# Row 0's state chain re-banked and re-ordered, inverse rows merged, one wait moved: a hybrid attention and mixture-of-experts kernel on eight cores

## The chip, the cores and the metric

The kernel runs on the 8 NeuronCores of one Trainium2 chip, each with its own two batch rows and no exchange between them. The metric is device microseconds of the slowest core; three runs of the kernel before gave 689.79, 688.76 and 687.88, median 688.76.

## What is computed

Input x is (16, 512, 256); core n takes rows 2n and 2n+1, called row 0 and row 1 here. Four residual layers follow: an RWKV-like linear attention (layer A), a mixture-of-experts FFN (16 routed experts, 4 chosen, 2 shared), a delta-rule attention (layer B), and the same FFN again. The change bears mostly on layer B:

```python
def step(S, inp):
    qt, kt, vt, bt = inp
    Sk = jnp.einsum('bhk,bhkv->bhv', kt, S)
    S = S + jnp.einsum('bh,bhk,bhv->bhkv', bt, kt, vt - Sk)
    ot = jnp.einsum('bhk,bhkv->bhv', qt, S)
    return (S, ot)
...
return (o - mu) / jnp.sqrt(var + 1e-05) * ln_w + ln_b
```

There are 8 heads of 32 channels and 512 tokens a row. The kernel works in chunks of 32 tokens: within a chunk a triangular system is inverted, and between chunks only the state S is carried.

## The kernel before

**Two blocks.** Block 1 (to about 290 us) holds layer A for both rows and FFN "fa" of row 0. Block 2 holds FFN "fb" three times (run 0: row 1's first FFN; run 1: row 0's second; run 2: row 1's second) and layer B of both rows. In each block every engine has its own instruction list, and all lists follow one hand-written order of steps, SCHEDULE_1 and SCHEDULE_2: a word such as `update.0.3` calls the function `update(0, 3)` of each engine that has one, and `+3` emits three pieces of the FFN run in progress (gate and up products in 512 columns, down products). Engines meet only through semaphores; within an engine the list is strictly in order, so a step that waits holds all that stands behind it.

**Layer B of a row.** `project`, `turn` and `pairs` (four tiles of 128 tokens) make q, k, v and the products inside chunks. `pairs` stores its result through a DRAM scratch and loads it as `problems` (MAT) with one problem a partition. `invert.row.r.step` (r = 1 to 15) on VectorE makes row r of two 16 x 16 triangular inverses, the diagonal blocks of a 32 x 32 one: step 0 multiplies (L1734), step 1 reduces (L1737), each once per block, so two instructions a step. `cross` (L1753 to L1765) fills the off-diagonal block. The inverses go through DRAM to the tile `solved`, and `apply` makes from them the solved values (UT) and keys (KBT).

**The state chain.** Steps g = 0 to 15, tile i = g // 4, chunk c = g % 4. For each step: TensorE multiplies the keys with S into bank KS, on top of the solved values (`key_state`, L1568), and the queries with S into bank OB (`query`, L1585); ScalarE copies the chunk out as vp (L1672); TensorE makes the state product in bank SP (`update`, L1601); VectorE masks it to the new S, tile d_s (L1783). In the text "S of step g" is that last instruction. Beside it, `solved_values` (L1554) puts the next tile's solved values in KS after the state product of c = 3, once all of the tile's copies are done; `values` (L1591) adds the products inside a chunk to OB, for step g between the pieces of step g + 1, and for c = 3 all at once in `update`. ScalarE then copies the tile's outputs out of OB (L1677, L1678, in its `update` of c = 3) and only then may the next tile's first query write OB (wait on os). `finish.row.i.part` normalises these outputs and adds them to X: part 0 statistics (L1792 to L1794) and a root on GpSimd, parts 1 and 2 four passes, part 3 the statistics for the FFN's norm, part 4 its normalisation.

**Order around the change.** Row 0's chain runs after FFN run 0 with row 1's projections, pairs and inverses between its steps; no FFN pieces stand in it. Row 1's chain runs between pieces of FFN run 1. Three of the eight PSUM banks form the ring for layer work (KS, OB and SP are the same three), three serve the FFN's gate, up and small products, and YA and YB hold the FFN's sums, unused while row 0's chain runs.

**Head of block 1.** SyncE issues x of row 0, constants, seven small loads for the mix (ld_mix), three loads `ld_proj` (WR of 1 MB, LNA, CC16), then the gate and up weights of 2.3 MB each. ScalarE waits for ld_proj before anything else, warms its table (L1026), copies the transposed input (L938), and goes on with tanh of the mix (L942), squares of the gate weights (L910, squares.0), tanh of dt (L951), the decay rates (L967), squares of the up weights. On VectorE `decay_weights` ends with L1113. TensorE transposes the input in L747; its first mix product is L755.

Of the kernel before, what the change touches and what calls it, by code (L numbers as in the profile page):

```python
# [54 lines left out]
    turn.0.1 +1 pairs.0.0 +1 project.0.2 +1 pairs.0.1 +2 weigh.0 turn.0.2 project.0.3 parts.0 +2 pairs.0.2 turn.0.3  # L55
    +4 pairs.0.3 +6 invert.0.1.0 +3 invert.0.1.1 invert.0.2.0 +1 invert.0.2.1 +1 invert.0.3.0 +3 invert.0.3.1
    invert.0.4.0 invert.0.4.1 invert.0.5.0 invert.0.5.1 +1 invert.0.6.0 +1 invert.0.6.1 +1 invert.0.7.0 invert.0.7.1
    +2 invert.0.8.0 +2 invert.0.8.1 +2 invert.0.9.0 +2 invert.0.9.1 +1 invert.0.10.0 +2 invert.0.10.1 invert.0.11.0
    +2 invert.0.11.1 +2 invert.0.12.0 +1 invert.0.12.1 +3 invert.0.13.0 +1 invert.0.13.1 +2 invert.0.14.0 +2
    invert.0.14.1 invert.0.15.0 +3 invert.0.15.1 +4 cross.0.0.0 +2 cross.0.0.1 +3 cross.0.1.0 cross.0.1.1 +4  # L60
    cross.0.2.0 +2 cross.0.2.1 +3 cross.0.3.0 +4 cross.0.3.1 +1 cross.0.4.0 cross.0.4.1 cross.0.5.0 +2 cross.0.5.1
    +3 cross.0.6.0 +6 cross.0.6.1 +1 cross.0.7.0 +6 cross.0.7.1 +7 ffn_out.0 norm_x2.1 apply.0.0 apply.0.1
    project_in.1 key_state.0.0 project.1.0 update.0.0 project.1.1 key_state.0.1 turn.1.0 update.0.1 project.1.2
    key_state.0.2 pairs.1.0 turn.1.1 update.0.2 project.1.3 pairs.1.1 key_state.0.3 turn.1.2 update.0.3
    key_state.0.4 finish.0.0.0 update.0.4 pairs.1.2 key_state.0.5 finish.0.0.1 turn.1.3 update.0.5 key_state.0.6
    finish.0.0.2 update.0.6 finish.0.0.3 pairs.1.3 key_state.0.7 update.0.7 finish.0.0.4 key_state.0.8 finish.0.1.0
    update.0.8 finish.0.1.1 key_state.0.9 finish.0.1.2 update.0.9 invert.1.1.0 invert.1.1.1 invert.1.2.0
    finish.0.1.3 invert.1.2.1 key_state.0.10 invert.1.3.0 invert.1.3.1 invert.1.4.0 update.0.10 invert.1.4.1
    invert.1.5.0 invert.1.5.1 invert.1.6.0 invert.1.6.1 invert.1.7.0 invert.1.7.1 finish.0.1.4 invert.1.8.0
    invert.1.8.1 invert.1.9.0 key_state.0.11 invert.1.9.1 finish.0.2.0 invert.1.10.0 update.0.11 invert.1.10.1  # L70
    invert.1.11.0 invert.1.11.1 invert.1.12.0 key_state.0.12 update.0.12 key_state.0.13 invert.1.12.1 finish.0.2.1
    invert.1.13.0 finish.0.2.2 finish.0.2.3 invert.1.13.1 update.0.13 invert.1.14.0 invert.1.14.1 invert.1.15.0
    invert.1.15.1 key_state.0.14 update.0.14 cross.1.0.0 key_state.0.15 finish.0.2.4 cross.1.0.1 cross.1.1.0
    finish.0.3.0 cross.1.1.1 cross.1.2.0 finish.0.3.1 cross.1.2.1 cross.1.3.0 cross.1.3.1 finish.0.3.2 update.0.15
    cross.1.4.0 finish.0.3.3 cross.1.4.1 finish.0.3.4 cross.1.5.0 cross.1.5.1 cross.1.6.0 cross.1.6.1 cross.1.7.0
    ffn_turn.1 route.1 cross.1.7.1 rank_groups.1 +7 rank_experts.1 apply.1.0 apply.1.1 +1 weigh.1 +2 key_state.1.0
# [90 lines left out]
def hybrid_layers(nc, x, maa, maa_w1, maa_w2, decay_w1, decay_w2, time_decay, u_col, w_rkvo, ln_a,  # L167
# [10 lines left out]
    with ctx:  # L178
# [405 lines left out]
        with ExitStack() as stack:  # L584
# [99 lines left out]
            with nc.Block() as block:  # L684
# [221 lines left out]
                def _(act):  # L906
# [452 lines left out]
        with ExitStack() as stack:  # L1359
# [72 lines left out]
            with nc.Block() as block:  # L1432
# [45 lines left out]
                def _(pe):  # L1478
# [117 lines left out]
                    def update(row, g):  # L1596
# [10 lines left out]
                        if c == 3:  # L1607
                            values(row, g, (0, DH))
# [336 lines left out]
```

## Time and profile before

| | |
|---|---|
| median of three runs | 688.76 us |
| the profiled execution | 687.59 us |
| its slowest core's span (core 7) | 685.8 us |
| spans of the eight cores | 678.2 to 685.8 us |
| TensorE matmul / VectorE / ScalarE / GpSimd busy, core 7 | 582.7 / 435.5 / 248.6 / 247.9 us |

Busy time is a mean over stages with different limits; stages are told apart by windows of time on one core. Times in rows are microseconds from the first instruction of the core. An fp32 matmul shows as two records.

### The profile page before, as it was taken

What the parts mean: (1) busy time and instruction counts of PE and PEld (TensorE: products, weight loads), DVE (VectorE), ACT (ScalarE), POOL (GpSimd) and SP (SyncE); (2) the same over time, 40 slices, a digit from 0 to 9 for tenths busy, and PEclk for the clock granted to TensorE, in tenths of its full rate; (3) what the DMA queues carried; (4) which work ended last, traced back from release to release, by engine and by line L of the source; (5) the groups of instructions that cost most, each with busy time, mean ns of one, the idle gap of its engine ahead of it and who ended that gap; (6) DMA issues with size and microseconds to landing.
All of it is one profiled execution on the core that took longest, in us unless ns stands there. A gap on an engine that the chain in (4) does not pass through costs nothing.

```text
span 685.8 us, 11448 instructions; the slowest of 8 cores (678.2 to 685.8 us)
## 1 busy us (share of the span) xinstructions
PE 582.7 (85%) x4526; PEld 364.0 (53%) x4526; DVE 435.5 (64%) x882; ACT 248.6 (36%) x509; POOL 247.9 (36%) x221
## 2 busy tenths in 40 slices
PE   1788886987899999887989979875589999989996
PEld 0264442764556666554546556654356666645654
DVE  3545579987957766565569974469963566763433
ACT  0348832416243323244623315621123333323332
POOL 1052498525344323237642325631011223222232
PEclk9788878987789999989999999995599999999999
DMA  7700013000031122020422130110023111013220
GB/s 223 236 1 0 1 36 103 3 0 1 1 78 33 32 43 66 2 92 9 101 95 63 46 63 2 24 41 1 30 33 101 41 48 46 17 43 114 62 61 32
DMA packets 35783, 34.71 MB, mean 51 GB/s; under 512 B 19601, under 2 KB 25810, under 8 KB 35218
## 3 DMA queue, kind: packets, MB, share of 16 engines
q1 hardware_dynamic: 35730, 33.98, 18.1%
q8 instruction: 36, 0.59, 0.4%
q14 instruction: 17, 0.14, 0.1%
HBM read 30.69 MB, written 3.28 MB: 50 GB/s over the span
## 4 chain that ended last, share of the span: by engine, by line
PE 34%; DVE 8%; POOL 5%; DMA 4%; ACT 3%; issue 2%; SPq 1%; POOLq 0%; DVEq 0%
PE bank L347 15%; PE bank L384 8%; PE bank L1601 2%; PE bank L1544 2%; POOL ss L1825 1%; PE bank L1591 1%; PE bank L1496 1%; POOL fb_hp L467 1%; DMA solved<-t_scratch 1%; POOL solved L1842 1%; PE bank L1526 1%; PE bank L1568 1%; DVE fb_h L563 1%; DVE q L1762 1%; DMA t_scratch<-inverses 1%
## 5 line engine op out<-in xcount | busy, mean ns | idle before, releaser
L467 POOL TENSOR_TENSOR fb_hp<-fb_h,fb_hp 128x512 f16<-128x512 f32 x54 | 64.6, 1196 | 161.7 <-ACT fb_hp L456 161.7
L384 PE MATMUL bank<-WD,fb_hp 128*128 128x256 f16 x648 | 81.8, 277 | 6.3 <-POOL fb_hp L467 6.3
L384 PEld LDWEIGHTS bank<-WD,fb_hp 128*128 128x128 f16 x648 | 62.6, 99 | 27.7 <-POOL fb_hp L467 11.9
L554 DVE TENSOR_TENSOR fb_th<-fb_th,fb_spread 128x512 f32<-128x512 f32 x48 | 36.4, 759 | 60.1 <-ACT fb_th L448 48.5
L456 ACT CAST fb_hp<-fb_h 128x512 f16<-128x512 f32 x54 | 33.4, 618 | 85.2 <-DVE fb_h L563 85.1
L347 PE MATMUL bank<-fb_xt,WU 128*128 128x512 f16 x216 | 55.0, 386 | 2.4 <-DVE fb_h L563 2.4
L347 PE MATMUL bank<-fb_xt,WG 128*128 128x512 f16 x216 | 56.0, 390 | 0.1
L448 ACT ACTIVATE fb_th<-bank,FS 128x512 f32<-128x512 f32 x54 | 37.1, 687 | 45.7 <-PE bank L347 45.6
L563 DVE SCALAR_TENSOR_TENSOR fb_h<-bank,FU,fb_th 128x512 f32<-128x512 f32 x54 | 40.5, 749 | 9.9 <-PE bank L347 5.1
L467 POOL TENSOR_TENSOR gate_down<-gate_down 128x512 f16<-128x512 f32 x18 | 21.4, 1187 | 53.6 <-ACT gate_down L456 53.6
L265 POOL TENSOR_TENSOR ve<-ve,consts 128x1 f32<-128x1 f32 (+1 forms) x20 | 16.0, 801 | 61.5 <-DVE ve L260 58.5
L347 PEld LDWEIGHTS bank<-fb_xt,WU 128*128 128x128 f16 x216 | 20.7, 99 | 27.1 <-DVE fb_h L563 3.9
L347 PEld LDWEIGHTS bank<-fb_xt,WG 128*128 128x128 f16 x216 | 20.9, 100 | 18.5 <-issue 2.8
L1269 POOL TENSOR_TENSOR wm<-we,consts 128x512 f32<-128x512 f32 x16 | 20.5, 1304 | 27.8 <-ACT we L967 27.7
L384 PE MATMUL bank<-WD,gate_down 128*128 128x256 f16 x216 | 27.7, 278 | 2.3 <-POOL gate_down L467 2.3
L1568 PE MATMUL bank<-d_s,kbT 128*32 128x128 f32 x128 | 22.4, 297 | 7.6 <-DVE d_s L1783 7.5
L347 PE MATMUL bank<-gate_down,WG 128*128 128x512 f16 x108 | 28.2, 393 | 0.2 <-DVE gate_down L484 0.2
L347 PE MATMUL bank<-gate_down,WU 128*128 128x512 f16 x108 | 28.1, 393 | 0.0
L347 PE MATMUL bank<-qT,WG 128*128 128x512 f16 x108 | 27.4, 391 | 0.0
L384 PEld LDWEIGHTS bank<-WD,gate_down 128*128 128x128 f16 x216 | 21.2, 100 | 11.0 <-POOL gate_down L467 4.5
L347 PE MATMUL bank<-qT,WU 128*128 128x512 f16 x108 | 26.2, 379 | 0.0
L1783 DVE TENSOR_TENSOR d_s<-bank,consts 128x256 f32<-128x256 f32 x30 | 12.7, 422 | 21.3 <-PE bank L1601 20.9
(322 smaller groups left out, 1270.9 us busy)
## 6 DMA issues: line engine op xcount, KB each, us to landing
fb_spread<-fb_weights SPq DMA_DIRECT2D x48, 256.0 KB, 3.3
up<-fa_weights SPq DMA_DIRECT2D x12, 256.0 KB, 4.0
gate_down<-in_gate SPq DMA_DIRECT2D x1, 2304.0 KB, 15.0
up<-in_up SPq DMA_DIRECT2D x1, 2304.0 KB, 21.9
gate_down<-in_down SPq DMA_DIRECT2D x1, 2304.0 KB, 12.7
X<-in_x SPq DMA_DIRECT2D x2, 512.0 KB, 14.0
WR<-in_w_rkvo SPq DMA_DIRECT2D x1, 1024.0 KB, 7.5
gate_down<-fa_weights SPq DMA_DIRECT2D x4, 256.0 KB, 4.0
```

The costliest lines, as they stand in the source:

```text
L265: pool.tensor_tensor(ve[row][:, a:b, 1], ve[row][:, a:b, 0], K32["nhalf"][:, 0:b - a], ALU.pow)\
L347: last = pe.matmul(bank[:, :], w[:, pw, a, e * EH:e * EH + EH], self.xt[k][:, px, a, :], start=a == 0 and n == 0, stop=a == NH - 1 and n == 2)
L384: last = pe.matmul((YA, YB)[t // 2][:, (t % 2) * C:(t % 2) * C + C], self.hp[:, e % 2, ph, t * P:t * P + P], WD[:, pw, e, :], start=e == 0 ...
L448: act.activation(self.th[:, :], GB[:, :], ACT.Silu, scale=FS[:, e:e + 1]).then_inc(self.s["tanh"], 1)
L456: act.copy(self.hp[:, e % 2, 0, :], self.h[:, :]).then_inc(self.s["hi"], 1)
L467: eng.tensor_tensor(self.hp[:, e % 2, 1, :], self.h[:, :], self.hp[:, e % 2, 0, :], ALU.subtract)\
L554: dve.tensor_tensor(th, th, self.spread[r % SLOTS], ALU.mult).then_inc(self.s["wd"], 1)
L563: dve.scalar_tensor_tensor(self.h[:, :], UBK[:, :], self.up_factor[:, e:e + 1], th, ALU.mult, ALU.mult).then_inc(self.s["h"], 1)
L1269: pool.tensor_tensor(WM[:, n, :].rearrange("p (h q) -> p h q", q=RQ), WE[row][:, i * RH + 8 * n:i * RH + 8 * n + 8].unsqueeze(2).to_broadc ...
L1544: last = pe.matmul(b[32 * (h % 4):32 * (h % 4) + 32, at:at + P], xs[:, 2 * n + j, 32 * h:32 * h + 32], TB[:, 2 * n + j, h, :], start=True, ...
L1568: last = pe.matmul(KS[rows, a * P:a * P + P], KBT[row][:, a, toks], S[:, a, :], start=False, stop=a == NH - 1)
L1601: last = pe.matmul(SP[:, a * P:a * P + P], KH[row][:, i, a * P:a * P + P], VP[:, c, a * P:a * P + P], start=g == 0 and a == 0, stop=True, ...
```

## The change

Five edits. (1) `solved_values` is issued one half at a time behind the state products of c = 1 and 2 of the tile before, for row 0 only. (2) Row 0's odd tiles use YB for the key-state products and YA for the outputs, so a tile waits for the tile two before it. (3) For row 0 half of `values` is issued behind the state product of its own step and half behind the next step's queries; the output copies of a tile are made by ScalarE after the first vp copy of the next tile, and in the order four `finish` parts move: 0.0.0, 0.1.0 and 1.2.0 behind the `update` they stood before, 0.2.0 behind that of the next step. (4) Each step of `invert` is one instruction over both blocks, through a four-dimensional view; MAT and INV grow by 32 elements. (5) ScalarE's wait for ld_proj moves from the head of its list to the first `turn_y`. Row 1's chain keeps its products and waits.

The words of SCHEDULE_2 before and after, where they differ:

```
before: key_state.0.4 finish.0.0.0 update.0.4
after:  key_state.0.4 update.0.4 finish.0.0.0
before: key_state.0.8 finish.0.1.0 update.0.8 finish.0.1.1 key_state.0.9 finish.0.1.2 update.0.9
after:  key_state.0.8 update.0.8 finish.0.1.0 finish.0.1.1 key_state.0.9 finish.0.1.2 update.0.9
before: invert.1.9.1 finish.0.2.0 invert.1.10.0 update.0.11 ... update.0.12 key_state.0.13 invert.1.12.1 finish.0.2.1
after:  invert.1.9.1 invert.1.10.0 update.0.11 ... update.0.12 finish.0.2.0 key_state.0.13 invert.1.12.1 finish.0.2.1
before: +3 finish.1.2.0 +1 update.1.12 +1
after:  +3 +1 update.1.12 finish.1.2.0 +1
```

```diff
                         b = late.wait_fill(act, ("yT", row, i))
+                        if row == 0 and i == 0:
+                            act.wait_ge(ld_proj, 3 * 16)
...
-                    act.wait_ge(ld_proj, 3 * 16)
                     act.wait_ge(warm, 1)
...
-            MAT, INV = t("problems", [P, DQ, DQ]), t("inverses", [P, DQ, DQ])
+            MAT_ALL, INV_ALL = (t(f"{name}", [P, 2 * DB * (DQ + 1)]) for name in ("problems", "inverses"))
+            MAT, INV = (both[:, 0:DQ * DQ].rearrange("p (a b) -> p a b", a=DQ) for both in (MAT_ALL, INV_ALL))
+            MAT_DIAG, INV_DIAG = (both[:, :].rearrange("p (b x) -> p b x", b=2)[:, :, 0:DB * DQ]
+                                  .rearrange("p b (i j) -> p b i j", i=DB) for both in (MAT_ALL, INV_ALL))
...
+            def states_of(row, i):
+                return (YB if row == 0 and i % 2 == 1 else KS)[:, 0:C]
+            def outputs_of(row, i):
+                return (YA if row == 0 and i % 2 == 1 else OB)[:, 0:C]
...
-                    def solved_values(row, i):
-                        if i >= 1:
-                            pe.wait_ge(D[row]["vs"], 4 * i)
+                    def solved_values(row, i, a):
+                        if i > 1 - row and a == 0:
+                            pe.wait_ge(D[row]["vs"], 4 * (i - 1 + row))
...
                                 last.then_inc(D[row]["ks"], 1)
+                            if row == 1 and c > 0:
+                                values(row, g - 1, (4 * a, 4 * a + 4))
                             query(row, g, a)
+                        if row == 0 and c > 0:
+                            values(row, g - 1, (4, 8))
...
-                        if c > 0:
-                            values(row, g - 1, (4 * a, 4 * a + 4))
-                        elif i > 0 and a == 0:
-                            pe.wait_ge(D[row]["os"], i)
+                        if i > 1 - row and (c, a) == (0, 0):
+                            pe.wait_ge(D[row]["os"], i - 1 + row)
...
                             last.then_inc(D[row]["up"], 1)
-                            if c == 3:
-                                solved_values(row, i + 1)
+                        if row == 0 and i + 1 < NT and c in (1, 2):
+                            solved_values(row, i + 1, c - 1)
+                        elif row == 1 and i + 1 < NT and c == 3:
+                            for a in range(NH):
+                                solved_values(row, i + 1, a)
                         if c == 3:
                             values(row, g, (0, DH))
+                        elif row == 0:
+                            values(row, g, (0, 4))
...
-                        act.copy(VP[rows, c, :], KS[rows, 0:C]).then_inc(D[row]["vs"], 1)
+                        act.copy(VP[rows, c, :], states_of(row, g // 4)[rows, :]).then_inc(D[row]["vs"], 1)
+                        if row == 0 and c == 0 and g > 0:
+                            copy_outputs(row, g // 4 - 1)
...
                     def update(row, g):
-                        if g % 4 == 3:
-                            act.wait_ge(D[row]["o"], g // 4 + 1)
...
+                        if g == DG - 1 or (row == 1 and g % 4 == 3):
+                            copy_outputs(row, g // 4)
...
-                        for b in range(2):
-                            at, tmp = slice(DB * b, DB * b + r), TMP_IN[:, b, 0:r, 0:r]
...
+                        tmp, shape = TMP_IN[:, :, 0:r, 0:r], [P, 2, r, r]
+                        if step == 0:
+                            dve.tensor_tensor(tmp, INV_DIAG[:, :, 0:r, 0:r],
+                                              MAT_DIAG[:, :, r, 0:r].unsqueeze(2).to_broadcast(shape), ALU.mult)\
+                               .then_inc(D[row]["mul"], 1)
+                        else:
+                            dve.tensor_reduce(INV_DIAG[:, :, 0:r, r], tmp, AX.X, ALU.add, negate=True)\
+                               .then_inc(D[row]["inv"], 1)
```

## Rows read from the trace of the kernel before

**Rows 1.** The page's first line: the profiled core's span and those of all.

```profile
span 685.8 us, 11448 instructions; the slowest of 8 cores (678.2 to 685.8 us)
```

**Rows 2.** Windows of core 7: busy us (instructions) of each engine, granted clock, DMA share.

```profile
450.00:460.00 10.00, 6.25 (x101) 4.49 (x96) 7.49 (x40) 2.19 (x6) 4.60 (x6) 0.98 0.18 58
460.00:480.00 20.00, 11.69 (x129) 8.68 (x128) 17.45 (x57) 2.92 (x8) 1.80 (x4) 0.50 0.00 1
...
515.00:610.00 95.00, 90.83 (x841) 58.69 (x841) 57.71 (x113) 30.78 (x59) 22.94 (x24) 0.98 0.15 46
```

**Rows 3.** Timeline of core 7's ScalarE: start us, us, instruction, [idle before, releaser].

```profile
17.26 0.20 ACT L1026 ACTIVATE warm<-warm 128x1 f32<-128x1 f32 x1 [15.06 <-DMA consts<-in_c]
...
37.17 0.22 ACT L967 ACTIVATE we<-bank 128x64 f32<-128x64 f32 x1 [4.93 <-PE bank L796]
```

**Rows 4.** The same for core 3's ScalarE.

```profile
13.98 0.20 ACT L1026 ACTIVATE warm<-warm 128x1 f32<-128x1 f32 x1 [11.78 <-DMA consts<-in_c]
...
36.01 0.22 ACT L967 ACTIVATE we<-bank 128x64 f32<-128x64 f32 x1 [4.93 <-PE bank L796]
```

**Rows 5.** Timelines of core 7 at the head: TensorE, then VectorE.

```profile
11.29 1.94 PE L747 MATMUL bank<-consts,N 128*128 128x128 f32 x8 [11.29 <-DVE N L272]
19.66 3.44 PE L755 MATMUL bank<-xf,W 128*128 128x512 f32 x4 [6.43 <-DVE xf L1132]
...
13.06 0.48 DVE L1113 TENSOR_SCALAR UB<-consts,UC 128x128 f32<-128x128 f32 x2
```

**Rows 6.** Timeline of core 0's ScalarE: squares.0.

```profile
23.94 4.14 ACT L910 ACTIVATE WD<-gate_down 128x2304 bf16<-128x2304 f32 x2 [1.00 <-DMA gate_down<-in_gate]
```

**Rows 7.** Instructions on tile problems (ns min/median/max); then VectorE's timeline in invert.1.

```profile
L1734 DVE TENSOR_TENSOR q<-inverses,problems x60: 150/224/1349, 347.5 to 473.4; 128x1 f32<-128x1 f32 x4, 128x4 f32<-128x4 f32 x4, 128x9 f32<-128x9 f32 x4, 128x16 f32<-128x16 f32 x4
L1753 DVE TENSOR_TENSOR q<-inverses,problems x8: 424/820/1215, 373.9 to 482.5; 128x1024 f32<-128x1024 f32 x2, 128x768 f32<-128x768 f32 x2, 128x512 f32<-128x512 f32 x2, 128x256 f32<-128x256 f32 x2
...
455.28 0.22 DVE L1734 TENSOR_TENSOR q<-inverses,problems 128x1 f32<-128x1 f32 x2
...
473.05 0.69 DVE L1734 TENSOR_TENSOR q<-inverses,problems 128x225 f32<-128x225 f32 x2
```

**Rows 8.** VectorE's timeline, core 7: S after steps 7, 8, 9.

```profile
449.08 0.42 DVE L1783 TENSOR_TENSOR d_s<-bank,consts 128x256 f32<-128x256 f32 x1 [0.68 <-PE bank L1601]
...
452.57 0.42 DVE L1783 TENSOR_TENSOR d_s<-bank,consts 128x256 f32<-128x256 f32 x1 [0.81 <-PE bank L1601]
...
454.94 0.42 DVE L1783 TENSOR_TENSOR d_s<-bank,consts 128x256 f32<-128x256 f32 x1
```

**Rows 9.** The chain that ended last: start us, us, what; two tile ends.

```profile
438.23 0.37 ACT N L1677
...
439.49 0.37 ACT vp L1672
...
449.04 0.45 PE bank L1554 x4
449.49 0.53 PE bank L1591 x13
...
450.95 0.30 PE bank L1585
```

**Rows 10.** Instructions on tile problems: its load.

```profile
L1452 SPq DMA_DIRECT2D problems<-a_scratch x2: 337/337/337, 344.1 to 451.0; - x2
...
DMA to landing us min/median/max: 3.2/3.3/3.3
```

**Rows 11.** VectorE's timeline, core 7: tile 2's outputs, S after steps 11, 12, 14.

```profile
462.78 0.43 DVE L1792 BATCH_NORM_STATS2 ost<-N 128x6 f32<-128x256 f32 x1 [0.76 <-ACT N L1678]
...
463.87 0.42 DVE L1783 TENSOR_TENSOR d_s<-bank,consts 128x256 f32<-128x256 f32 x1
...
467.12 0.42 DVE L1783 TENSOR_TENSOR d_s<-bank,consts 128x256 f32<-128x256 f32 x1 [0.92 <-PE bank L1601]
...
474.64 0.42 DVE L1783 TENSOR_TENSOR d_s<-bank,consts 128x256 f32<-128x256 f32 x1 [0.19 <-PE bank L1601]
```

More of the change, by code:

```diff
@@ L59 @@
[L59 to L63, printed above, removed]
@@ L79 @@
[L79 to L82 removed]
+    turn.0.1 +1 pairs.0.0 +1 project.0.2 +1 pairs.0.1 +2 weigh.0 turn.0.2 project.0.3 parts.0 +2 pairs.0.2 turn.0.3 +4
@@ L83 @@
+    +1 finish.1.2.1 +2 key_state.1.13 finish.1.2.2 +2 update.1.13 +1 key_state.1.14 +1 update.1.14 +1 key_state.1.15 +1
     finish.1.2.3 finish.1.2.4 +1 update.1.15 +2 finish.1.3.0 +3 finish.1.3.1 finish.1.3.2 +5 finish.1.3.3 +1
@@ L1547, in apply @@
                             last.then_inc(late.filled, 1)
-                    def solved_values(row, i):
-                        if i >= 1:
-                            pe.wait_ge(D[row]["vs"], 4 * i)
-                        for a in range(NH):
-                            pe.matmul(KS[:, a * P:a * P + P], UT[row][:, a, i * P:i * P + P], ident[:, :],
-                                      start=a == 0, stop=False)
+                    def solved_values(row, i, a):
+                        if i > 1 - row and a == 0:
+                            pe.wait_ge(D[row]["vs"], 4 * (i - 1 + row))
+                        pe.matmul(states_of(row, i)[:, a * P:a * P + P], UT[row][:, a, i * P:i * P + P], ident[:, :],
+                                  start=a == 0, stop=False, skip_group_check=True)
                     def key_state(row, g):
-                        rows, toks = slice(32 * (g % 4), 32 * (g % 4) + 32), slice(g * 32, g * 32 + 32)
+                        i, c = g // 4, g % 4
+                        rows, toks = slice(32 * c, 32 * c + 32), slice(g * 32, g * 32 + 32)
                         if g == 0:
@@ L1590, in values @@
                         for h in range(*heads):
-                            last = pe.matmul(outputs(g)[:, 32 * h:32 * h + 32], PT[row][:, i, h, :],
-                                             VP[:, c, 32 * h:32 * h + 32], start=False, stop=h == DH - 1)
+                            last = pe.matmul(outputs(row, g)[:, 32 * h:32 * h + 32], PT[row][:, i, h, :],
+                                             VP[:, c, 32 * h:32 * h + 32], start=False, stop=h == DH - 1, skip_group_check=True)
                         if c == 3 and heads[1] == DH:
@@ L1730, in invert @@
                             dve.wait_ge(D[row]["mul"], r)
-                        for b in range(2):
-                            at, tmp = slice(DB * b, DB * b + r), TMP_IN[:, b, 0:r, 0:r]
-                            if step == 0:
-                                last = dve.tensor_tensor(tmp, INV[:, at, at],
-                                                         MAT[:, DB * b + r, at].unsqueeze(1).to_broadcast([P, r, r]), ALU.mult)
-                            else:
-                                last = dve.tensor_reduce(INV[:, at, DB * b + r], tmp, AX.X, ALU.add, negate=True)
-                        last.then_inc(D[row][("mul", "inv")[step]], 1)
+                        tmp, shape = TMP_IN[:, :, 0:r, 0:r], [P, 2, r, r]
[6 more added lines that the diff above has]
+                               .then_inc(D[row]["inv"], 1)
                     def cross(row, part, step):
```

69 lines of the change are left out of this document (37 added, 32 removed).

## The prediction, made before the changed kernel was seen

> **What bounds the kernel now.** I read the page's head first: the eight spans run from 678.2 to 685.8 us [rows 1], and the page is the slowest core's, core 7. The time of a run is that of the slowest, so a gain counts by what slow cores get. The profiled execution took 687.59 us, 1.8 around its span and 1.2 under the median of 688.76; I work against core 7's span and take the sum from the median.
>
> Then the windows of core 7 [rows 2]. From 515 us on TensorE is busy 90.8 of 95 us: a matmul-bound FFN, which only slides if what precedes it ends sooner. At 450 to 460 TensorE is busy 6.3 of 10 us and VectorE 7.5: neither is full, row 0's state chain walks step by step. At 460 to 480 VectorE is full (17.5 of 20) and TensorE is granted 0.50 of its clock, 1.2 GHz, after those thin ten microseconds. So the change touches three places: the head (the moved wait), the chain, and VectorE's row of inverses beside the chain's end (455 to 495), whose result releases apply of row 1 and all the FFN behind it.
>
> **Head: the wait moved.** ScalarE's first act waits for a load until 17.26 us on core 7 and reaches the decay rates (L967) at 37.17 [rows 3]; core 3, an early one, has 13.98 and 36.01 [rows 4]. The transposes that ScalarE could copy start at 11.29 and take 1.94 for two banks [rows 5], so the first is there at 12.3, and from the first act to the first mix product (L755, 19.66) it is 2.4. VectorE, in between, is in L1113 until 13.54 [rows 5], 0.4 after it would be asked: L755 comes near 15.1, 4.5 earlier on core 7. It does not all arrive. From first act to L967 core 7 took 19.9 us, core 3, which started early, 22.0: the same work in a slower form, so that most of a head start was lost. With that form an act in effect at 12.7 gives 34.7: core 7 gains 2.5, core 3 1.3. Squares.0 stands in ScalarE's queue and waits for the gate load, landed at 23.94 on core 0, and takes 4.14 [rows 6]: free at 28.1, early enough for 34.7. For the maximum over cores I take **2.0 us**; ends 0 (a load holds it after all) and 4.5. The weights WR are still waited for by TensorE itself in use; no DMA is moved, and the queue of ScalarE holds nothing else ahead of the moved wait that uses those loads.
>
> **Row 0's inverse rows, in FFN 0.** Thirty steps lose one VectorE instruction each. Price: a pair of one-element products takes 0.23 us where one takes 0.15; the pair of 225 elements takes 0.69. Single ones of 256 and 1024 elements take 0.42 and 1.22, that is 0.15 and 1.04 ns per element, so one of 450 would take 0.62 [rows 7]. So 0.07 a step, 30 x 0.07 = 2.1 us a row. In FFN 0 TensorE covers it until VectorE fills up near its end; I take **0.2 us**, ends 0 and 0.6 (cover gone for the last eight steps). The merged access keeps inner rows of up to 15, so I expect no slower element.
>
> **The chain before row 1's inverses.** A middle step, S of step 8 to S of step 9, is 2.37 us; the one before it, at a tile's end, 3.49 [rows 8]. What the tile's end adds is seen in the chain of waits: solved values 0.45, values 0.53, and only at 450.95 the query products that waited for two output copies [rows 9]. With the other banks the copies leave the path: 1.1 less. At the tile's end before, vp is copied at 439.49, behind output copies that begin at 438.23 when ScalarE is free [rows 9]: it can start then, 1.2 less. Within a middle step the values leave the place between the two key-state products, where all overlap (0 to 0.05 gained), and the new place behind the state product takes half of 0.45 and half of 0.53, 0.5, in the shadow of S, 0.42 and its waits: nothing.
> That is 2.3 for the chain, but I don't carry it. Finish.0.1.0 to .2 stand ahead of S of step 9, and their input now comes behind vp of step 8, near 450.2 (450.95, less 1.2, and 0.45 for vp). From the copied outputs to that S it is 4.0 us now; most is statistics, a root and four passes of 0.42, so I take 3.7: 453.9, where the chain would be ready at 452.6. S of step 9 gains **1.0 us**. The problems' load is issued at 451.0 and lands 3.3 later [rows 10], 1.0 before the first inverse row; it moves with the chain, so it just does not hold.
>
> **Beside row 1's inverses.** From S of step 9 to the last at 474.64 is 19.7 us. VectorE is idle 0.76 for the copied outputs at 462.78, which stand ahead of S of step 11 (463.87), 0.92 before S of step 12 and 0.19 before the last [rows 11]. Now those outputs aren't asked for until step 12, so S of 11 comes some 3 us sooner; but then finish.0.2.0 stands behind step 12, and the chain at half clock needs 3.25 a step [rows 11], which I estimate leaves as much idleness as before in new places. The 2.1 of merged rows remains: **2.0 us**. Ends of both chain parts together: 1.0 (half of the merged rows) and 4.4 (2.3 + 2.1).
>
 The pair at 0.23 shows the second overlapping the first, so the trace disagrees.
>
> Everything after VectorE's last row (store, load, apply, FFN 1 and 2) only slides, also row 1's own chain, whose code does the same as before. **Sum:** 2.0 + 0.2 + 1.0 + 2.0 = 5.2 us; 688.8 - 5.2 = **683.6 us**. Its own range is 681.5 to 685.5, as TensorE's clock level differs among cores at places I can't place.
>
> **Rivals.**
> 1. A load holds the head: head 0.5. For it: core 3 started 3.3 us before core 7 and was only 1.2 ahead at L967 [rows 3, 4]. Against: squares.0 is free in time. 685.1 us.
> 2. VectorE's own order takes the chain's gain back: finish pieces ahead of S at steps 9 and 13, or the problems' load. For: S of step 9 is held so in my own sum. 1.0 instead of 3.0: 685.6. With rival 1 as well 687.1, which can't be told from no change.
> 3. Each instruction removed saves its whole 0.15 and not 0.07, as the second one's overlap counts again in the next step. Against: the pair's row. 30 x 0.08 more, 2.4: 681.2. The skill's rule above goes the same way.
> 4. Slower: TensorE is granted half clock from 436 on. A step costs 3.25 (S of step 11 to 12) instead of 2.37, and bare of VectorE's cover the products behind the state product, 1.0 at half clock, stick out 0.45: 1.3 for each of seven steps, 9.1, less 5.2: 692.7. The point from which it decides is a clock that falls before about 445. For: it fell at 460 after ten thin microseconds [rows 2], and the chain before is as thin. Against: those ten still had 0.98, and the chain gets denser.
>
> About 0.3% (2.1 us) is what a measurement of this kernel can tell from no change.
>
> **Chances.** The forecast 0.56; rival 1 alone 0.12; rival 2 alone 0.13; both 0.05; rival 3 0.09; rival 4 0.05. The cases faster by over 0.3% hold 0.90, of which I move 0.06 to no change, as rivals 1 and 2 lie within 1.1 to 1.6 us of the bound at 686.7: faster 0.84, same 0.11, slower 0.05. The range: low end 679.5 (rival 3 with the head at 3 and FFN 0 at 0.6), high end 687.2 (rivals 1 and 2).
>
> **What would show it.** ScalarE's first act (the warm tile) no later than 3 us, xt copied near 12.3, L967 near 34.7; 30 instructions at L1734 and its reduce instead of 60 each, 0.15 to 0.62 us each; no query waiting for N between steps 3 and 4 or 7 and 8, S of those steps 2.4 to 2.6 apart; the last S of row 0 and the last row of inverses 5 us earlier than now, and a distance from there to the end unchanged. Wrong if L967 doesn't move, if VectorE waits for the problems, if S of step 13 is later by more than the merged rows save, or if the clock falls before 445.

## The result, and the profile after

Over 18 runs each the changed kernel took 684.42 us at the median, the kernel before 688.61. The ratio of the two is 0.995, 95% interval [0.9931, 0.9968]: 3.4 us faster, where 5.2 were forecast. The ratios in this document compare only executions in which no die ran at a lowered clock, while the medians count all, so that the two can differ a little (the medians above are 4.2 us apart). The profiled execution has this first line, to be held against [rows 1]:

```profile
span 682.4 us, 11388 instructions; the slowest of 8 cores (672.7 to 682.4 us)
```

There are 60 instructions fewer, as the merged rows promise. The slowest span is 3.4 us shorter. From core to core and from execution to execution the same instruction moves by some us, in part because TensorE's clock level changes at different places; so I read each stage as the mean over all eight cores of one profiled execution. "S9" is the start of S of step 9 on VectorE, a pair of marks is the distance between them; "last row" is the start of VectorE's last `cross` instruction of row 1 (a reduction, before at L1765), whose result releases apply of row 1. I took the start times from each core's timeline and averaged them.

```
us, mean of 8 cores                 before   after   difference   forecast
first product of block 2, TensorE      299.1   296.5      -2.6        -2.0   (head)
  -> first apply of row 0            108.1   106.7      -1.4        -0.2   (FFN 0)
  -> S3                               27.3    27.8      +0.5         0      (27.4 to 27.9 in all others)
S3 -> S4                              4.19    2.80     -1.39
S4 -> S7                              8.43    9.31     +0.88
S7 -> S8                              3.49    2.30     -1.19
S8 -> S9                              2.57    4.24     +1.67
  S3 -> S9 together                  18.68   18.65      0.0        -1.0   (chain)
S9 -> last row                       38.28   38.01      -0.3        -2.0   (beside the inverses)
last row -> end                      191.3   191.6      +0.3         0
mean span                            682.7   679.3      -3.5        -5.2
```

These means hide one thing. The kernel before was not the same on all its cores: where TensorE's clock fell 13.4 us after S8 (three cores) S3 to last row took 55.6 to 55.7 us, where it fell 0.6 to 0.7 us after S8 (two cores) 58.9, and the other three lie between. The changed kernel takes 56.3 to 57.0 on every core. So its mean is 0.3 us shorter, but no core of it is as quick as the best three were before.

**Head.** Core 7's ScalarE at the head, start, duration, instruction and the idle time before it (to hold against [rows 3]):

```profile
2.03 0.20 ACT L1026 ACTIVATE warm<-warm 128x1 f32<-128x1 f32 x1
10.84 0.59 ACT L937 COPY xt<-bank 128x512 f32<-128x512 f32 x1 [8.61 <-PE bank L746]
...
22.37 4.14 ACT L909 ACTIVATE WD<-gate_down 128x2304 bf16<-128x2304 f32 x2 [4.57 <-DMA gate_down<-in_gate]
...
31.24 0.22 ACT L966 ACTIVATE we<-bank 128x64 f32<-128x64 f32 x1 [4.26 <-PE bank L795]
```

Nothing holds ScalarE until the transposed input is there: the first act is at 2.0 us on all eight cores. The decay rates (L967 before, L966 now) come 5.9 us earlier on this core, 2.6 on the mean (36.3 to 33.7). The squares wait for their load as before and are out of the way in time.

**Merged rows.** Instructions on the tile problems on the profiled core (to hold against [rows 7, 10]), and below it VectorE's timeline for the first and the last product:

```profile
L1757 DVE TENSOR_TENSOR q<-inverses,problems x30: 154/322/1276, 346.0 to 469.1; 128x2 f32<-128x2 f32 x2, 128x8 f32<-128x8 f32 x2, 128x18 f32<-128x18 f32 x2, 128x32 f32<-128x32 f32 x2
```

```profile
452.10 0.15 DVE L1757 TENSOR_TENSOR q<-inverses,problems 128x2 f32<-128x2 f32 x1
...
469.09 0.63 DVE L1757 TENSOR_TENSOR q<-inverses,problems 128x450 f32<-128x450 f32 x1
```

Thirty instead of 60, 0.15 us for both blocks at the small end and 0.63 at the large one: the forecast had 0.15 and 0.62.

**The tile's end.** VectorE's timeline on the profiled core (core 5) from S7 to S14, whole lines with the other work left out (to hold against [rows 8, 11]). L1807 is the new S, L1816 to L1826 are finish.0.1.0 to .2 and then the same of tile 2:

```profile
445.22 0.42 DVE L1807 TENSOR_TENSOR d_s<-bank,consts 128x256 f32<-128x256 f32 x1 [0.67 <-PE bank L1615]
...
447.52 0.42 DVE L1807 TENSOR_TENSOR d_s<-bank,consts 128x256 f32<-128x256 f32 x1 [1.56 <-PE bank L1615]
447.86 0.42 DVE L1816 BATCH_NORM_STATS2 ost<-N 128x6 f32<-128x256 f32 x1
...
449.41 0.94 DVE L1822 TENSOR_SCALAR N<-N,omv,ove 128x256 f32<-128x256 f32 x1 [0.73 <-POOL ove L1880]
450.38 0.43 DVE L1823 TENSOR_TENSOR N<-N,LNB 128x256 f32<-128x256 f32 x1
450.84 0.43 DVE L1825 TENSOR_TENSOR N<-N,LNB 128x256 f32<-128x256 f32 x1
451.30 0.42 DVE L1826 TENSOR_TENSOR X<-N,X 128x256 f32<-128x256 f32 x1
451.76 0.42 DVE L1807 TENSOR_TENSOR d_s<-bank,consts 128x256 f32<-128x256 f32 x1
...
455.01 0.42 DVE L1807 TENSOR_TENSOR d_s<-bank,consts 128x256 f32<-128x256 f32 x1 [0.89 <-PE bank L1615]
...
459.02 0.42 DVE L1807 TENSOR_TENSOR d_s<-bank,consts 128x256 f32<-128x256 f32 x1
...
462.27 0.42 DVE L1807 TENSOR_TENSOR d_s<-bank,consts 128x256 f32<-128x256 f32 x1 [1.18 <-PE bank L1615]
...
467.57 0.42 DVE L1807 TENSOR_TENSOR d_s<-bank,consts 128x256 f32<-128x256 f32 x1
...
470.81 0.42 DVE L1807 TENSOR_TENSOR d_s<-bank,consts 128x256 f32<-128x256 f32 x1 [0.43 <-PE bank L1615]
```

From S7 to S8 the step is now 2.30, as a middle step: no output copy stands in it. But S9 at 451.76 has no idle time before it: it stood in VectorE's own list behind seven instructions and a root on GpSimd. And from there on every step is 3.2 us or more. TensorE's timeline on the same core says why. These are its last products of `update.0.8` (half of that step's values), and the first product that reads S9:

```profile
449.94 0.44 PE L1605 MATMUL bank<-vp,pT 128*32 128x32 f32 x8
452.24 0.42 PE L1580 MATMUL bank<-d_s,kbT 128*32 128x128 f32 x1 [1.86 <-DVE d_s L1807]
```

TensorE was done and waited 1.86 us for that S, and its products of one kind take 0.42 us after the wait where the same product took 0.30 a step earlier (L1580 at 448.00). The windows of core 5 (busy us of each engine, then granted clock, DMA share, GB/s) place the fall:

```profile
444.00:448.00 4.00, 2.94 (x40) 2.31 (x41) 1.65 (x5) 1.48 (x5) 0.00 (x0) 1.00 0.20 33
448.00:452.00 4.00, 1.94 (x30) 1.43 (x30) 3.07 (x8) 0.36 (x1) 1.44 (x2) 1.00 0.47 135
452.00:456.00 4.00, 3.31 (x39) 2.64 (x42) 2.80 (x15) 0.36 (x1) 2.53 (x4) 0.51 0.00 0
456.00:460.00 4.00, 3.36 (x41) 2.57 (x35) 3.69 (x14) 0.36 (x1) 0.69 (x1) 0.50 0.00 0
460.00:464.00 4.00, 3.37 (x34) 2.16 (x30) 2.47 (x8) 1.25 (x4) 0.49 (x1) 0.50 0.00 0
```

TensorE is busy 1.94 of 4 us while VectorE finishes tile 1, and then it is granted 1.2 GHz. Read in windows of 1 us, the fall comes 4.6 to 6.0 us after S8 on all eight cores of the changed kernel; in the kernel before it came 0.6 to 0.7 us after S8 on two cores and 6.8 to 13.4 on the other six.

**The step before.** TensorE's timeline of core 5 from the state product of step 4 to the next key-state product:

```profile
435.16 0.71 PE L1615 MATMUL bank<-vp,kh 128*128 128x128 f32 x4 [0.95 <-ACT vp L1691]
435.81 0.44 PE L1605 MATMUL bank<-vp,pT 128*32 128x32 f32 x8
436.38 0.64 PE L1537 MATMUL bank<-solved,kbT 128*32 128x128 f32 x16
436.82 0.65 PE L1537 MATMUL bank<-solved,khT 128*32 128x128 f32 x16
437.29 0.27 PE L1580 MATMUL bank<-d_s,kbT 128*32 128x128 f32 x1
```

S of step 4 is at 435.91 and would have let L1580 start near 436.4. The values' new place is ahead of row 1's `pairs` (L1537) in TensorE's list, so pairs and then the key-state products come later by what was moved. That is how I read the +0.88 from S4 to S7, three steps; experiment 8 tests half of it.

### The profile page after: what moved, and what is told of

The parts are those of the page before. It is cut to its first block, busy times and chain, and to the rows that moved or that the text cites. A ratio compares the mean times of both kernels' runs of the same rounds, so it can differ in the third digit from the quotient of the medians.

```text
span 682.4 us, 11388 instructions; the slowest of 8 cores (672.7 to 682.4 us)
## 1 busy us (share of the span) xinstructions
PE 585.2 (86%) x4526; PEld 366.1 (54%) x4526; DVE 430.2 (63%) x822; ACT 248.6 (36%) x509; POOL 248.2 (36%) x221
## 4 chain that ended last, share of the span: by engine, by line
PE 34%; DVE 10%; POOL 4%; ACT 3%; DMA 3%; issue 2%; SPq 1%; POOLq 0%; DVEq 0%
PE bank L346 15%; PE bank L383 8%; PE bank L1615 2%; PE bank L1507 2%; PE bank L1555 2%; PE bank L1605 1%; DMA solved<-t_scratch 1%; PE bank L1580 1%; PE bank L1537 1%; POOL ss L1849 1%; POOL fb_hp L466 1%; DVE fb_h L562 1%; DVE q L1786 1%; POOL solved L1866 1%; DMA t_scratch<-inverses 1%
## 5 line engine op out<-in xcount | busy, mean ns | idle before, releaser
L383 PE MATMUL bank<-WD,fb_hp 128*128 128x256 f16 x648 | 80.1, 273 | 6.8 <-POOL fb_hp L466 6.8
L447 ACT ACTIVATE fb_th<-bank,FS 128x512 f32<-128x512 f32 x54 | 37.1, 688 | 46.6 <-PE bank L346 46.6
L1807 DVE TENSOR_TENSOR d_s<-bank,consts 128x256 f32<-128x256 f32 x30 | 12.7, 423 | 24.3 <-PE bank L1615 24.0
L1691 ACT COPY vp<-bank 32x256 f32<-32x256 f32 x32 | 11.6, 363 | 43.3 <-PE bank L1580 42.8
L1615 PE MATMUL bank<-vp,kh 128*128 128x128 f32 x120 | 22.1, 312 | 6.1 <-ACT vp L1691 6.1
L1605 PE MATMUL bank<-vp,pT 128*32 128x32 f32 x512 | 26.6, 207 | 0.4 <-ACT vp L1691 0.4
## 6 DMA issues: line engine op xcount, KB each, us to landing
gate_down<-in_down SPq DMA_DIRECT2D x1, 2304.0 KB, 12.1
```

Of the source, the lines that this page charges most:

```text
L383: last = pe.matmul((YA, YB)[t // 2][:, (t % 2) * C:(t % 2) * C + C], self.hp[:, e % 2, ph, t * P:t * P + P], WD[:, pw, e, :], start=e == 0 ...
L447: act.activation(self.th[:, :], GB[:, :], ACT.Silu, scale=FS[:, e:e + 1]).then_inc(self.s["tanh"], 1)
L1605: last = pe.matmul(outputs(row, g)[:, 32 * h:32 * h + 32], PT[row][:, i, h, :], VP[:, c, 32 * h:32 * h + 32], start=False, stop=h == DH - ...
L1615: last = pe.matmul(SP[:, a * P:a * P + P], KH[row][:, i, a * P:a * P + P], VP[:, c, a * P:a * P + P], start=g == 0 and a == 0, stop=True, ...
```

## The experiments

Distances are means over eight cores of one execution, to be held against these: in the kernel before 4.19 us (S3 to S4), 8.43 (S4 to S7), 3.49 (S7 to S8), 2.57 (S8 to S9) and 56.96 (S3 to last row); in the changed kernel 2.80, 9.31, 2.30, 4.24 and 56.66. Ratios are to the kernel before, timed beside each experiment on the same chip.

**1. The moved wait alone** (in the kernel before):

```diff
                         b = late.wait_fill(act, ("yT", row, i))
+                        if row == 0 and i == 0:
+                            act.wait_ge(ld_proj, 3 * 16)
...
-                    act.wait_ge(ld_proj, 3 * 16)
```

> The kernel before with the moved wait alone. My theory (the head gives its share in full, after some loss to the clock): mean over the cores, block 2's first product (L1487) comes at 296.5 us instead of 299.1, all later distances as in the kernel before (L1487 to the first apply product 108.1, S of step 3 to S of step 14 37.7), time 2.0 to 2.8 below before. Rival (the gate load or the clock holds the head, and the gain of the whole comes from elsewhere): L1487 within 1 us of 299.1, time within 1 us of before.

Measured: 684.42 us, ratio 0.9938 [0.9914, 0.9962]; rates at 33.2 on the mean, block 2 at 295.7, 3.4 us earlier than before. By the ratio that is 4.3 us, more than the 2.0 to 2.8 expected. The one edit gives as much as the whole change does. It touches nothing from S3 on, yet S3 to last row is 56.60 here and 56.96 before: the mean of that distance moves by 0.4 us with the places at which the cores' clocks fall.

**2. The merged rows alone**, the last hunks of the diff in the kernel before, with MAT and INV:

```diff
-                        for b in range(2):
...
+                        tmp, shape = TMP_IN[:, :, 0:r, 0:r], [P, 2, r, r]
```

> The kernel before with the merged inverse rows alone. My theory (merged rows shorten FFN 0's end, since row 0's inverses and cross stand on VectorE there): L1487 to first apply 106.7 instead of 108.1, and S of step 9 to the last inverse row 2 us shorter only as far as VectorE, not the chain, was the bound: 0.5 to 1.5 us. Time 1.5 to 2.9 below before. Rival (the prediction's: nothing in FFN 0, 2.0 beside row 1's inverses): L1487 to apply 108, S of step 9 to last inverse row 2.0 shorter.

Measured: 686.34 us, ratio 0.9964 [0.9937, 0.9991]. Block 2 to the first apply is 106.6 instead of 108.1 and S9 to last row 37.2 instead of 38.3. The second of these is not all the rows' doing: seven of the eight cores have 37.2 to 37.3, and three cores of the kernel before had 37.1 to 37.2 already. One window of core 0, first of the kernel before, then of this one:

```profile
350.00:360.00 10.00, 8.89 (x53) 4.72 (x51) 9.62 (x40) 2.96 (x5) 4.11 (x4) 1.00 0.18 65
```

```profile
350.00:360.00 10.00, 9.59 (x62) 5.78 (x61) 8.44 (x19) 3.05 (x5) 5.30 (x5) 1.00 0.26 70
```

Here row 0's small steps stand between FFN pieces. VectorE was full (9.62 of 10) and TensorE not (8.89); now 8.44 and 9.59. In the kernel before the small steps were held up here, as this pair of products on VectorE (core 0) beside GpSimd's own product shows; ahead of it a pair of 9 elements took 0.25:

```profile
352.20 1.23 DVE L1734 TENSOR_TENSOR q<-inverses,problems 128x16 f32<-128x16 f32 x2
352.22 1.18 POOL L467 TENSOR_TENSOR fb_hp<-fb_h,fb_hp 128x512 f16<-128x512 f32 x1 [2.87 <-ACT fb_hp L456]
```

Summed over L1734 and L1737 on each core, row 0's steps took 15.8 us before and take 12.1 merged, row 1's 11.7 before and 9.8 merged, on every core. So row 0 gained 3.7 us of VectorE's time and row 1 1.9.

**3. The chain edits alone**: other banks, moved products, later copies and the new order of words, with the old wait and the old rows (shown against the changed kernel):

```diff
-            MAT_ALL, INV_ALL = (t(f"{name}", [P, 2 * DB * (DQ + 1)]) for name in ("problems", "inverses"))
...
+            MAT, INV = t("problems", [P, DQ, DQ]), t("inverses", [P, DQ, DQ])
...
+                    act.wait_ge(ld_proj, 3 * 16)
```

> The changed kernel without the moved wait and without the merge: new banks, moved products, later copies and the new order alone. My theory (finish pieces ahead of S of steps 9 and 13 give back what the banks gained): S of steps 3 to 4 shorter by 1.4, 7 to 8 by 1.2, but 8 to 9 longer by 1.7 and 12 to 13 longer by 1; S of step 3 to the last inverse row 0 to 1 us longer than in the kernel before (56.9), time within 1 us of before. Rival (the chain's gain is real and the merge costs): S of step 3 to last inverse row 1 us or more shorter.

Measured: 689.49 us, ratio 1.0022 [0.9999, 1.0045]; S3 to S4 2.80, S4 to S7 9.30, S7 to S8 2.31, S8 to S9 4.24; S9 to last row 38.9, 0.6 more than before. The 2.6 us of the two tile ends are there, and are all given back by S9. By the ratio the kernel is 1.5 us slower, a little outside the 1 us expected, though the interval reaches down to no change.

**4. The wait and the rows, no chain edit** (edits 1 and 2 together):

> The kernel before with the moved wait and the merged rows, without the banks, moved products, later copies and new order. My theory (from e1_head 0.9938, e2_merge 0.9964 and e3_chain 1.0022, parts that add): 0.9938 x 0.9964 = 0.990 of the kernel before, some 681.7 us, faster than the changed kernel by 0.3 to 0.7%; S of step 3 to last inverse row 55.7 as in e2_merge against 56.7 in the changed kernel. Rival (the parts don't add: the whole chain of gains ends in the same VectorE stretch): 0.993 to 0.995, no different from the changed kernel.

Measured: 684.18 us, ratio 0.994 [0.9917, 0.9963]; S3 to last row 56.13, last row at 487.0 on the mean against 487.7 of the changed kernel. Without any chain edit it stands no later than the changed kernel. Its ratio missed the forecast 0.990: the two parts' own ratios would multiply to 0.990, and its interval reaches to 0.992 only. The ratio lies where the rival had it (the parts don't add, 0.993 to 0.995). The head gave 3.0 here and FFN 0 0.7, less than each gave alone; whether that is more than the spread between executions stays open. On seven cores S3 to last row is 55.7 to 55.8, and 58.7 on the one whose clock fell 0.6 us after S8.

**5. VectorE's order, first attempt.** The changed kernel, with S of steps 9 and 13 ahead of the finish parts and the inverse rows spread between the steps. Words from step 8 on:

```diff
-update.0.8 finish.0.1.0 finish.0.1.1 key_state.0.9 finish.0.1.2 update.0.9
+update.0.8 finish.0.1.0 key_state.0.9 update.0.9 finish.0.1.1 finish.0.1.2
```

> The changed kernel with VectorE's pieces between S of step 8 and cross.1.0 in another order: S of steps 9 and 13 no longer behind finish parts 1 and 2 of the tile before, inverse rows 1 to 4 behind S of step 10. No piece added or removed. My theory (the order takes back the gain): S of step 8 to 9 back to 2.4 to 3.3, VectorE's idle time between S of step 8 and S of step 14 from 3.6 us to under 1.5, last inverse row 1.5 to 2.5 us earlier relative to S of step 8 than the changed kernel's 42.3, time 1 to 2.5 below the changed kernel's. Rival (the chain at half clock is the bound there, whatever the order): last inverse row within 0.5 us of 42.3.

Measured: 684.33 us, ratio 0.9943 [0.9923, 0.9962]. S8 to S9 fell to 2.31, but S10 to S11 rose from 4.01 to 5.55 and S3 to last row to 58.54. Neither the theory (a shorter distance) nor its rival (the same distance) held. On core 3, VectorE's timeline and then GpSimd's:

```profile
453.73 2.87 DVE L272 TENSOR_SCALAR N<-X,mv,ve 128x256 f32<-128x256 f32 x1
456.52 0.19 DVE L1758 TENSOR_TENSOR q<-inverses,problems 128x50 f32<-128x50 f32 x1
```

```profile
452.83 3.62 POOL L1876 MEMSET solved<- 128x1024 f32 x4
```

An instruction of 0.41 us took 2.87, until GpSimd's clearing of `solved` was over. The order put finish.0.1.4 right onto it.

**6. The second order.** S9 as above, S11 ahead of the fifth row and finish.0.1.4 behind the eighth, and some of the later rows one step earlier or later:

```diff
-key_state.0.11 finish.0.1.4 invert.1.5.0 invert.1.5.1 update.0.11
+key_state.0.11 update.0.11 invert.1.5.0 ... invert.1.8.1 finish.0.1.4 key_state.0.12
```

> The changed kernel with VectorE's pieces between S of step 8 and cross.1.0 in a second order: as in e4_spread S of 9 and 13 ahead of finish parts 1 and 2, but finish.0.1.4 away from GpSimd's clears of solved and more inverse rows ahead of S of 12 and 13. My theory: S of step 10 to 11 back from 5.6 to about 3.3, S of step 8 to last inverse row 41.0 to 41.8 against 42.3 in the changed kernel and 44.1 in e4_spread; time 0 to 1.5 us below the changed kernel. Rival (the chain's steps at half clock set the end whatever the order): 42.3 or more.

Measured: 682.99 us, ratio 0.9933 [0.9912, 0.9953]; S8 to S9 2.31, S10 to S11 2.63, S3 to last row 54.44, S8 to last row 40.04, better than forecast.

**7. The first order with that one instruction moved**, to just ahead of S12:

```diff
-key_state.0.11 finish.0.1.4 invert.1.5.0 ... key_state.0.12 update.0.12
+key_state.0.11 invert.1.5.0 ... key_state.0.12 finish.0.1.4 update.0.12
```

> e4_spread with one word moved: finish.0.1.4 (VectorE normalises a tile, L272) from behind inverse row 4 to just ahead of update.0.12. Theory (that piece took 2.87 us instead of 0.41 because GpSimd was clearing solved): it takes 0.4 again and S of step 10 to 11 falls from 5.6 to 3.2, last inverse row relative to S of step 8 from 44.1 to about 41.8. Rival (the piece is slow by what it reads or by a pending semaphore): it is slow wherever it stands, 2 us or more.

One execution, 681.54 us; S10 to S11 is 3.12 instead of 5.55, as expected, and S3 to last row 54.45 against 58.54 of experiment 5. That is 4.1 us for 2.4 us less of waiting: the clock also fell later, 16 to 19 us after S8 on every core where it had been 9 to 12. On core 3 the same instruction again, with the clearing over at 454.41 and this one begun just before:

```profile
454.14 0.41 DVE L272 TENSOR_SCALAR N<-X,mv,ve 128x256 f32<-128x256 f32 x1
```

**8. The values back** between the key-state products, in the changed kernel:

```diff
-                            if row == 1 and c > 0:
+                            if c > 0:
                                 values(row, g - 1, (4 * a, 4 * a + 4))
...
-                        elif row == 0:
-                            values(row, g, (0, 4))
```

> The changed kernel with row 0's values products back between the key-state products, as row 1 has them; solved values still in halves behind the state products of steps 1 and 2. Theory (moved products stand ahead of row 1's pairs in TensorE's list): S of step 4 to S of step 7 back from 9.3 toward 8.6, all other steps within 0.1. Rival (what lengthened steps 4 to 7 is GpSimd's expansion for the pairs or ScalarE's output copies): 9.1 to 9.3 as in the changed kernel.

Measured: 682.28 us, ratio 0.9918 [0.989, 0.9946]. S4 to S7 is 8.85 instead of 9.31: half of the 0.88 is back. The other half may be the solved values, still ahead of pairs; no run moved them. One other stretch changed against what was expected: S9 to last row is 37.1 instead of 38.0. The clock fell 5.2 to 5.9 us after S8, as in the changed kernel, but on six cores it came back about 3 us later, here on core 0:

```profile
448.00:450.00 2.00, 1.89 (x15) 1.39 (x7) 1.38 (x8) 0.36 (x1) 1.32 (x2) 0.50 0.00 0
...
452.00:454.00 2.00, 1.11 (x20) 0.88 (x19) 1.86 (x7) 0.00 (x0) 0.00 (x0) 1.00 0.00 0
```

Those six have 36.4 to 36.9 from S9 to last row, the two whose clock stayed down 37.9.

**9. Experiment 7 timed in five rounds.**

> The same kernel as h4_late_norm, now timed in five rounds beside the others of this call. Theory (VectorE's order took the chain's gain back): mean last inverse row at 484.4 as in its single profile, ratio 0.991, between 0.989 and 0.993, against 0.995 of the changed kernel. Rival (what the order gives back is lost on the slowest core, whose clock falls elsewhere): ratio 0.994 or more although the mean span is near 676.6.

Measured: 683.68 us, ratio 0.9893 [0.9862, 0.9924], the lowest of all; S3 to last row 54.44 again. Last row was at 487.2 on the mean and not at 484.4, since block 2 itself began 2.0 us later in this execution (297.7 against 295.7, the same program): absolute places of one execution carry that much, while the distances of these two executions agree to 0.01 us (all their clocks fell at about the same step). VectorE's S of core 5, S8 to S14 (other lines left out), and the windows of the same core:

```profile
447.31 0.42 DVE L1808 TENSOR_TENSOR d_s<-bank,consts 128x256 f32<-128x256 f32 x1 [1.56 <-PE bank L1616]
...
449.62 0.42 DVE L1808 TENSOR_TENSOR d_s<-bank,consts 128x256 f32<-128x256 f32 x1 [1.14 <-PE bank L1616]
...
451.99 0.42 DVE L1808 TENSOR_TENSOR d_s<-bank,consts 128x256 f32<-128x256 f32 x1 [0.25 <-PE bank L1616]
...
455.11 0.41 DVE L1808 TENSOR_TENSOR d_s<-bank,consts 128x256 f32<-128x256 f32 x1
...
462.79 0.41 DVE L1808 TENSOR_TENSOR d_s<-bank,consts 128x256 f32<-128x256 f32 x1
```

```profile
448.00:452.00 4.00, 3.11 (x52) 2.33 (x45) 2.43 (x9) 0.73 (x2) 0.54 (x1) 1.00 0.42 135
452.00:456.00 4.00, 2.86 (x53) 2.15 (x52) 3.55 (x18) 0.36 (x1) 2.77 (x4) 1.00 0.00 0
456.00:460.00 4.00, 2.96 (x44) 2.06 (x40) 3.73 (x14) 1.46 (x4) 1.90 (x3) 1.00 0.01 4
```

S8 is at nearly the same time as in the changed kernel (447.52), S14 8.0 us earlier (470.81 there). Only 2.2 us of that reach the last row, as VectorE, with its row of inverses, is busy 9.6 of the 10 us from 465 on and 9.3 of the next 10. TensorE is busy 3.11 of 4 us from 448 and keeps 2.4 GHz; in this execution the clock falls 16 to 19 us after S8 on every core.

**10. The same order with the old chain** (the wait, the merged rows and the order, but no other banks, no moved product, no later copy):

> The kernel before with the moved wait and the merged rows (h1_head_merge) and VectorE's order of h4_late_norm, but without the other banks, the moved products and the later copies. It tells what the chain edits are worth once VectorE's order does not hold them. Theory (worth about 2 us there): S3 to S4 4.2, S7 to S8 3.5, S4 to S7 8.4, the outputs' copies stand again ahead of the tiles' first steps; last inverse row at 486.0 to 487.0, some 2 us after k2_late_norm_timed, ratio 0.993 to 0.995. Rival (the chain edits are worth nothing; the order alone is the gain): last inverse row within 0.5 us of k2_late_norm_timed, ratio equal within 0.001.

Measured: ratio 0.9943 [0.9909, 0.9976]; S3 to S4 4.20, S7 to S8 3.49, S4 to S7 8.43, S3 to last row 56.95. The same chain edits are worth 2.5 us on this stretch under this order (56.95 to 54.44), and cost 0.5 under the order they came with (56.13 in experiment 4, 56.66 changed). These are means with one core each, in experiments 4 and 10, whose clock fell 0.6 us after S8; on the other seven the same edits gain 2.1 (56.5 to 54.4) and cost 0.5 to 1.2 (55.8 against 56.3 to 57.0). Here the clock fell 20 to 21 us after S8 on those seven: the late fall goes with the order, not with the banks. Last row is only 1.0 us later than in experiment 9 and not 2, since block 2 began 1.3 us earlier here (296.4). The two intervals of the ratios still touch. So the order alone isn't the gain: with the old chain it is 0.8 us longer than the old order (56.95 to 56.13).

**11. The order and the values back together.**

> The changed kernel with two repairs together: VectorE's order of h4_late_norm (S of steps 9 and 13 ahead of the finish parts, finish.0.1.4 just before S of step 12) and row 0's values back between the key-state products, as in h3_values_back. Theory (the tile ends' gains were lost in places of their own, VectorE's order and TensorE's list, so the repairs add up): S of step 4 to S of step 7 8.85 us instead of 9.31, S of step 8 to the last inverse row 40.0 to 40.5, last inverse row on the mean of the eight cores at 483.7 to 484.2, ratio to the kernel before 0.990, between 0.988 and 0.992. Rival (the values stand in the way of the key-state products when VectorE isn't what holds a step): S4 to S7 9.3 or steps 8 to 11 longer by 0.2 each than in h4, last inverse row at 484.5 or later, ratio 0.992 or more.

Measured: ratio 0.9901 [0.9868, 0.9934]; S4 to S7 8.85, S8 to last row 40.04, S3 to last row 53.99, the shortest. Against experiment 9 the distance is 0.45 shorter, and the times can't tell them apart. Last row was at 485.3, where the rival has it, but only as block 2 began at 296.4, 0.7 later than in experiment 7; the distances are the theory's. Either of the two is 3 to 4 us better than the changed kernel by the ratios (0.990 and 0.989 against 0.995), of which only the interval of experiment 9 stands clear of the changed kernel's.

## Why the prediction was right on the whole, and where not

Faster and within its range: 684.42 us against 683.6, or 3.4 us of gain by the ratio against 5.2. Its terms did not come out so well. The head and FFN 0 gave more than was said and the two terms of the chain almost nothing, so that the total came near is in part luck.

- **"Head 2.0"**: right in mechanism, under-sized. Measured 2.6 at the start of block 2, 3.4 in experiment 1; over all ten executions with the moved wait block 2 starts at 296.2 on the mean, and at 299.2 over the three without. The first act, the copy (forecast 12.3, core 7 has 10.84, core 5 13.57 as its transposes came later) and the squares' place were as said. Rival 1 is out: no load holds it.
- **"Row 0's inverse rows, in FFN 0, 0.2"**: mis-sized, 1.4 measured (1.5 in experiment 2, but 0.7 in experiments 4 and 10; 1.2 on the mean of all ten executions with merged rows). I took it that TensorE covers VectorE's row until near its end. The window of 350 to 360 above shows VectorE full at the row's beginning, where small steps stand between FFN work that needs VectorE too. And the row's own saving was 3.7 us and not the 2.1 I gave it. The pair of 1.23 above, beside a GpSimd product, is an example of what single instructions can lose there; that the extra 1.6 comes from fewer such meetings is likely but not shown. That this window is where the time came from is read, not tested by itself.
- **"The chain before row 1's inverses, 1.0"**: the step that failed, with the next. The tile ends gave what was said (1.39 and 1.19; forecast 1.2 and 1.1), but two costs ate it. The moved products, costed at nothing "in the shadow of S", stand ahead of pairs, and S4 to S7 became 0.88 longer; experiment 8, with the values moved back, gave half of it back. And S9 stood behind the finish parts 4.24 us after S8, where my 453.9 implied 3.6: the first pass took 0.94 and not 0.41, beside a GpSimd clearing.
- **"Beside row 1's inverses, 2.0"**: 0.3. Merged rows alone gave 1.1 on the mean there (experiment 2) and nothing against the best cores of the kernel before, though VectorE's own time fell by 1.9: the rest turned into waiting. What was left went with the clock: the hold at S9 left TensorE idle for 1.9 us, it fell to 1.2 GHz 5 us after S8, and steps of 3.2 us or more took the place of 2.3. In every execution that holds S9 back (the changed kernel, experiments 3 and 8) the clock fell 4.6 to 6.0 us after S8 on all eight cores; with S9 freed (experiments 5 to 7, 9 to 11) 9 to 21 us after it on all cores but one. The order shifts other work of VectorE too, so this shows what the order does; the idle time was not changed by itself. I had the half clock from 460 in the sum as it was before; I did not ask what the hold at S9 would do to it.
- **Rival 2**, VectorE's own order takes the chain's gain back, is what happened, with 0.3 left of its 1.0. It was in my sum only for step 9 and for idleness. Experiments 5 to 7, 9 and 10 show it: with the order changed and nothing else, S3 to last row goes from 56.66 to 54.44 (experiments 6 and 9); experiment 5, where one instruction ran into GpSimd's clearing, shows that not every order does it. The other thing that rival named, the problems' load, held nothing: VectorE's first row begins at 452.10, without idle time before it.
- **Rival 4**, slower from an early half clock: the fall came earlier in the chain on most cores, at 446.8 to 454.4 us, but not before 445. It cost part of a gain and turned nothing over.
- **What follows only slides**: right, 0.3 us in 191.

## What to carry to other kernels

When a chain is freed on one engine, write down the next engine's list around each step of the chain: the freed step is worth only what no older work in that list takes back, and here the same edits cost 0.5 us under one order and gave 2.5 under another, on the mean of the cores. An edit "in the shadow" must be checked against every other job behind it in the same list, not against the chain alone. Where TensorE is thinly used, a stall of 2 us can cost more than itself, as the clock may fall behind it and stretch the later steps (3.2 us for 2.3 here); look at the granted clock before and after the place.

## What the runs showed of the hardware

- A VectorE tensor_scalar on SBUF (128x256, fp32) took 2.87 us instead of 0.41 when it began 0.9 us into 3.6 us of GpSimd memsets, and ended 0.15 us after them. A tensor_scalar begun 0.16 us after a single memset of 0.95 us took 0.94 (L1822 above). The Trainium skill, page "GPSIMD Engine Reference", section "Specifications", has GpSimd's SBUF interfaces shared with VectorE, in contention with VectorE instructions in a 2-port mode or with two SBUF inputs: the trace agrees in part. The products of the inverse rows, with two SBUF inputs, took 1.23 us for a pair instead of some 0.25 beside a GpSimd product of 1.18, but beside the memsets they took their usual 0.19 (a product of 32 elements in experiment 5), so for them it counts what GpSimd runs. In which mode the tensor_scalar ran no row shows.
- A four-dimensional view with inner rows of 15 elements costs VectorE nothing against two plain ones: 0.63 us for 450 elements, where the pair of 225 took 0.69.
- The place of TensorE's fall to half clock moved by 10 us and more with the order of the words alone: 4.6 to 6.0 us after S8 in the changed kernel, 16 to 19 in the reordered one (experiments 7 and 9), with the same products on TensorE.
